# Projections, V and gate layer one unit later in TensorE's order, in the phase of the second attention

**Profile.** One profiled execution on the slowest core, in us unless ns is written; L12 is line 12 of the kernel. 1 busy time (PEld: TensorE's weight loads), 2 busy tenths in 40 slices (PEclk: granted clock), 3 DMA queues, 4 the chain that ended last, 5 costly groups with the idle time before them and its releaser, 6 DMA issues.

```text
span 426.3 us, 7793 instructions
## 1 busy us (share of the span) xinstructions
PE 369.3 (87%) x2922; PEld 254.9 (60%) x2930; DVE 291.3 (68%) x592; ACT 225.4 (53%) x455; POOL 165.3 (39%) x254
## 2 busy tenths in 40 slices
PE   3888798989869988999899989998798997969852
PEld 2764475767556756677667766776466653646431
DVE  7246559655694579688878887796969546497450
ACT  1712147217714774875577557756654776506520
POOL 1770102214402362726273626354503525614530
PEclk9979599999997999999999999999999999999885
DMA  7997000414342433335242616071501241320010
GB/s 234 254 275 215 7 8 1 114 37 111 78 129 59 104 102 74 80 84 143 58 104 61 174 29 149 13 202 38 127 1 52 62 102 51 103 94 6 2 50 25
DMA packets 34361, 38.47 MB, mean 90 GB/s; under 512 B 6988, under 2 KB 29900, under 8 KB 34324
## 3 DMA queue, kind: packets, MB, share of 16 engines
q1 hardware_dynamic: 31268, 28.80, 27.3%
q0 software_dynamic: 3056, 9.18, 7.3%
HBM read 9.35 MB, written 2.10 MB: 27 GB/s over the span
## 4 chain that ended last, share of the span: by engine, by line
PE 61%; DVE 21%; ACT 6%; issue 6%; DMA 3%; SPq 1%; POOL 1%; DVEq 0%; ACTq 0%; POOLq 0%
PE side L987 12%; PE weighed L1196 9%; PE side L1110 7%; PE scoreT L1158 6%; PE side L976 5%; PE score L1128 5%; DVE nmaxB L791 5%; PE scoreT L1176 3%; PE score L1144 3%; DVE invA L843 3%; PE scoreT L976 3%; ACT prob L477 3%; DVE nmaxA L791 2%; PE side L1290 2%; PE score L1141 2%
## 5 line engine op out<-in xcount | busy, mean ns | idle before, releaser
L477 ACT ACTIVATE prob<-scoreT 128x512 f32<-128x512 f32 x224 | 131.3, 599 | 105.1 <-PE scoreT L1176 64.7
L791 DVE TENSOR_REDUCE nmaxA<-score 128x2 f32<-128x512 f32 x128 | 85.8, 685 | 49.8 <-PE score L1128 48.9
L791 DVE TENSOR_REDUCE nmaxB<-score 128x2 f32<-128x512 f32 (+1 forms) x96 | 65.0, 684 | 23.7 <-PE score L1144 22.6
L341 POOL TENSOR_SCALAR_AFFINE_SELECT prob<-prob 128x256 f32<-128x256 f32 (+1 forms) x96 | 46.0, 485 | 79.4 <-ACT prob L477 78.0
L1128 PE MATMUL score<-KA,QA 96*128 96x256 bf16 x256 | 49.7, 277 | 6.9 <-DVE nmaxA L791 6.2
L1158 PE MATMUL scoreT<-QA,KA 98*128 98x256 bf16 x256 | 48.9, 274 | 3.4 <-ACT prob L477 3.4
L987 PE MATMUL side<-oA,w2qk 128*128 128x256 f32 x128 | 36.4, 412 | 10.8 <-DVE oA L874 10.7
L351 POOL TENSOR_TENSOR rA<-fA,partA 128x512 f32<-128x512 f32 x16 | 18.5, 1156 | 58.3 <-ACT partA L463 58.3
L987 PE MATMUL side<-x,w_wqk 128*128 128x256 f32 x128 | 33.6, 395 | 6.9 <-DMA x<-xT_in 6.9
L1176 PE MATMUL scoreT<-QB,KB 98*128 98x256 bf16 (+1 forms) x256 | 37.1, 249 | 2.0 <-ACT prob L477 1.7
L1158 PEld LDWEIGHTS scoreT<-QA,KA 98*128 98x128 bf16 x256 | 21.7, 98 | 28.4 <-issue 10.4
(11 more groups left out here) (175 smaller groups left out, 612.4 us busy)
## 6 DMA issues: line engine op xcount, KB each, us to landing
KA<-partA SPq DMA_DIRECT2D x40, 128.0 KB, 3.0
QA<-partA SPq DMA_DIRECT2D x40, 128.0 KB, 3.8
KB<-partB SPq DMA_DIRECT2D x40, 128.0 KB, 2.5
QB<-partB SPq DMA_DIRECT2D x40, 128.0 KB, 2.5
x<-xT_in POOLq DMA_DIRECT2D x8, 256.0 KB, 8.3
xres<-xo_in POOLq DMA_DIRECT2D x6, 256.0 KB, 5.6
y_out_dram<-ybuf POOLq DMA_DIRECT2D x5, 256.0 KB, 4.7
QA<-partA POOLq DMA_DIRECT2D x8, 128.0 KB, 3.0
```

The source lines that it names most:

```text
L341: pool.affine_select(out=block, in_=block, compare_op=ALU.is_ge, fill=0.0, base=0, pattern=[[0, 2 if i < 4 else 4], [1, P]], channel_multi ...
L477: act.activation(prob[unit % 2][:, at:at + 2 * S], scoreT[k % 2][:], ACT.Exp, scale=SCALE).then_inc(t_exp[n], 1)
L791: dve.tensor_reduce(to, score[k % 2][:].rearrange("p (h s) -> p h s", s=cols), AX.X, ALU.max, negate=True).then_inc(s_max[n], 1)
```

**Starting point.**

- median of 3 runs: 423.96 us (423.07 to 424.12)
- profiled execution: 427.99 us, span 426.3 us
- PE (TensorE) busy: 369.3 us (87%)
- DVE (VectorE) busy: 291.3 us (68%)
- ACT (ScalarE) busy: 225.4 us (53%)
- POOL (GpSimd) busy: 165.3 us (39%)
- one B phase, 235.70 to 248.50 us (12.80 us): PE 11.61, DVE 11.65, ACT 6.20 us busy, granted clock 1.00
- the same, 248.50 to 256.00 us (7.50 us): PE 7.46, DVE 5.45, ACT 5.30 us busy, granted clock 1.00
- chain that ended last: PE 61%, DVE 21%, ACT 6%, issue 6%, DMA 3%

**Computes.**

```python
# x: (8, 256, 256), 16 heads of 16; for each of the 8 batches:
def first(x, c):                        # attention A, not causal, gated
    q, k, v = heads(x @ Wqkv.T + bqkv)
    attn = softmax(q @ k.T / 4)
    coh = sigmoid(tanh(concat(x, c) @ Wc1.T + bc1) @ Wc2.T + bc2)   # the gate
    mod = attn * coh
    mod = mod / (mod.sum(-1) + 1e-8)
    mod = 0.79 * mod + 0.21 * field(c)  # a softmax over positions
    return (mod @ v) @ Wout.T + bout

def second(h):                          # attention B, causal
    q, k, v = heads(h @ Win.T + bin)
    return softmax(where(j > i, -inf, q @ k.T / 4)) @ v @ Wo.T + bo

x = x + second(first(x, c))
x = x + ffn(quaternion_filter(x))       # linear, folded into one matrix here
```

**Change tried.** In the B phase the hidden layer moves from units 2 and 3 to 3 and 4, V from 4 and 5 to 5 and 6, the four halves of the projections from 7 to 10 to 8 to 11. At unit 11 the last one stands behind the weighing. ScalarE evicts the hidden layer after unit 5 in place of 4, the first projection after 10 in place of 9, and its split, the second eviction and the second split all follow the exponential of unit 11. The code behind the loop, for the last batch, is as it was.

```diff
--- before.py
+++ after.py
@@ -590,16 +590,15 @@
                         exps_b(s - 2, k)
                     if k == 1 and there(s):
                         take_even("A", s, 1)
-                    if k == 4 and s >= 0 and there(s + 1):
+                    if k == 5 and s >= 0 and there(s + 1):
                         gate_hidden(s + 1)
                     if k == 8 and there(s - 2):
                         take_even("B", s - 2, 0)
                     if there(s):
-                        if k == 9:
+                        if k == 10:
                             store_qk("B", s, 0)
-                        if k == 10:
+                        if k == 11:
                             split_high("B", s, 0)
-                        if k == 11:
                             store_qk("B", s, 1)
                             split_high("B", s, 1)
 
@@ -1404,10 +1403,10 @@
                     if s == -1 and k in (1, 2, 3, 4):
                         spectral(0, k - 1)
                     if s >= 0 and there(s + 1):
-                        if k in (2, 3):
-                            hidden(s + 1, k - 2)
-                        if k in (4, 5):
-                            values_a(s + 1, k - 4)
+                        if k in (3, 4):
+                            hidden(s + 1, k - 3)
+                        if k in (5, 6):
+                            values_a(s + 1, k - 5)
                     if s == 0:
                         if k == 4:
                             rotated()
@@ -1416,10 +1415,10 @@
                     if there(s - 2) and k in (5, 7, 11):
                         weigh("B", s - 2, {5: 0, 7: 1, 11: 2}[k])
                     if there(s):
-                        if k in (7, 8):
-                            project_b(s, 0, k - 7)
-                        if k in (9, 10):
-                            project_b(s, 1, k - 9)
+                        if k in (8, 9):
+                            project_b(s, 0, k - 8)
+                        if k in (10, 11):
+                            project_b(s, 1, k - 10)
                     if k == 11 and s >= 0 and there(s + 1):
                         gate_logits(s + 1)
```

**Effect.** New time over old: 0.9855, so faster.

The changed kernel took 418.04 us (median of 6 runs, 417.5 to 420.33) against 424.04 us of before (6 runs, 421.69 to 425.2): a ratio of 0.9855, 95% interval 0.9817 to 0.9893, or 6.1 us (4.5 to 7.8 us) less. It is faster, and by twice what was forecast.

The account below looks back on a forecast made before the run. TensorE was taken to bind the phase mostly, VectorE its middle. Score unit's 0.56 us, plus V's eviction, less ScalarE's cost: about 0.5 us a step, 6 times is 3.0 us; 424.0 minus 3.0 is 421.0 us, range 418.8 to 424.3 us.

Parts of the forecast that it names:

- VectorE's chain keeps its length, so the first projection still starts near 248.4 us: Mid B phase: no instruction is taken away, so VectorE, busy 11.65 of 12.80 us, delivers oA no earlier.
- the unit of scores between weighing and projection: Between seventh weighing and first projection: one score unit fills TensorE's wait, leaving one less behind; gain 0.56 us.
- the shorter wait for V's eviction: Around the projections in the B phase: may add 0.1 to 0.2 us of gain.
- the loss at ScalarE: At the phase's end: second eviction and split right ahead of the first and the gate's exponentials cost 0.1 to 0.2 us.
- The early steps, counted half: The two early of seven steps lack the second attention's exponentials, so each counted half, making 6 times 0.5 us.
- The rival, ScalarE's evictions holding back the gate: Phase end: last projection's eviction delays exponentials and gate, some 0.8 against 0.56 us a step; about 425.7 us; slower 0.12.

**Why the forecast had the direction and half the size.**

**The main cause.** TensorE waited for oA (the normalised output of the first attention, made by VectorE) in the middle of each B phase, and this wait is gone: 10.7 us in the kernel before, 1.5 us after. Each full B phase is 0.97 us shorter (19.72 to 18.75 us), and this is made of two separate parts. With hidden layer and V alone one unit later a full phase took 19.17 us (0.54 us less before the first projection); with the projections alone one unit later it took 19.29 us (0.43 us less behind it). Both together give the 0.97 us.

**The step that failed: "VectorE's chain keeps its length, so the first projection still starts near 248.4 us".** It was read off a busy share (11.65 of 12.80 us), as if a busy engine couldn't be made faster by the order of another one. The chain became 0.54 us shorter, 10.21 to 9.67 us from the transpose of the first attention's maxima to the projection. Of this, 0.18 us is the earlier start of the gate's product (scores came earlier, as unit 2 no longer holds the hidden layer), 0.24 us its duration (0.64 to 0.40 us) and 0.16 us that of the denominator product (0.57 to 0.41 us); these make 0.58 us, of which 0.56 us reach oA and 0.54 us the projection. That moving the layers causes it is shown: with them alone it is 9.67 us to the projection, with the projections alone 10.22 us. That the two durations fell because GpSimd is no longer active at that moment rests on the traces: in six of them the gate's product took 0.63 or 0.64 us in the 15 cases that started with 0.36 us of a masking instruction left, and 0.40 to 0.43 us in the 33 others, among them all of the steps 0 and 1, in which no masking runs yet. A kernel with GpSimd's masking made small was not tried.

**Right: the unit of scores between weighing and projection, but with a term missing.** The forecast was 0.56 us from one unit less behind the first projection, 0.1 to 0.2 us more from the shorter wait for V's eviction, and 0.1 to 0.2 us lost at ScalarE, thus about 0.5 us. It measured 0.43 us. V's eviction gave 0.20 us (3.11 to 2.91 us from the first half projection to the third), and the loss at ScalarE is there as described: the wait of the transpose for the gate's exponential grew from 0.33 to 0.43 us. But from the third half projection to that transpose the phase became only 0.23 us shorter (6.40 to 6.17 us), not by the 0.56 us of the unit less the 0.10 us of that wait. So another 0.23 us were lost in TensorE's own sequence there, which the forecast didn't have. That the sum came close to 0.5 us is in part luck.

**The early steps, counted half, were mis-sized.** The forecast gave steps 0 and 1 together 0.5 us; the traces show 1.52 and 1.73 us, and the kernel with the change in these two steps alone was 3.4 us faster (2.2 to 4.6 us). In step 0, all of it at the full clock, the setup products of the output weights stand between the moved pieces, and both the first projection and VectorE's setup copies come earlier. In step 1 the first projection starts 9.47 us after the transpose either way, because the wait for oA (2.69 us, now 0.44 us) turned into one for the maxima of unit 6 (1.75 us). What is saved there lies behind it, and most of it is clock: TensorE was busy 15.73 us in this phase before and 14.52 us after with the same matmuls, at a mean granted clock of 0.83 and 0.91. That is 1.21 of the 1.73 us; the order gave the other 0.52 us.

**The rival, ScalarE's evictions holding back the gate, did not come.** It needed 0.8 us of extra waiting a step; 0.10 us came.

In sum: full steps 5 times 0.97 against 5 times 0.5 us, early steps 3.25 against 0.5 us, 8.1 us in the profiled pair in place of 3.0. So 2.35 us of the miss lie in the full steps and 2.75 us in the early ones, where 1.2 us of them are clock. The timed runs show 6.1 us (4.5 to 7.8 us), and the profiled pair lies just above that. How large the clock's part is in a timed run can't be told: the kernel before took 427.2 us at a mean granted clock of 0.952 and 421.5 to 421.8 us at 0.968 in 31 runs, and an A phase of three of the kernels took 1.5 to 3.0 us longer in a stretch at the lower clock. For the same reason the timed runs can't show that the parts add up: layers and projections alone make 3.7 us, late and early steps alone 7.3 us, against 6.1 us for the whole. That rests on the traces' full B phases, which repeat within 0.01 us.

**What to carry to other kernels.**

When an engine waits for another in the middle of a software pipeline, ask not only what can fill the wait but what the first engine puts ahead of the data that the second one is waiting for: taking long pieces out of the units in which the chain starts gave 0.54 us, the filler 0.43 us. A busy share near one does not make a chain incompressible; look at the durations of the same instruction across steps, and where they differ (0.40 and 0.64 us here), at what another engine does at that moment. Units of setup work hung into the same loop move with an edit and have to be counted apart.

**What the runs showed of the hardware.**

**VectorE and GpSimd.** A product of two SBUF operands (128x256, float32) took 0.40 us alone and 0.64 us when it started 0.27 us into a masking instruction of GpSimd (start 242.67 us, 0.64 us long). A VectorE instruction of the same size with one operand in PSUM was not longer beside such a masking instruction: 0.46 us at 234.15 us with GpSimd from 234.12 us on, and 0.47 us at 241.86 us in the kernel before, with none. GpSimd is held up too. In the changed kernel a masking instruction that started together with such a product took 0.68 us, and the next of its size 0.41 us:

```profile
240.71 0.68 POOL L341 TENSOR_SCALAR_AFFINE_SELECT prob<-prob 128x256 f32<-128x256 f32 x1 [0.80 <-ACT prob L477]
240.72 0.41 DVE L868 TENSOR_TENSOR numA<-numA,denA 128x256 f32<-128x256 f32 x1
...
242.36 0.41 POOL L341 TENSOR_SCALAR_AFFINE_SELECT prob<-prob 128x256 f32<-128x256 f32 x1 [0.97 <-ACT prob L477]
```

The Trainium skill, page "SBUF — State Buffer", section "Who interferes with whom", says that a VectorE instruction with two SBUF inputs contends with a GpSimd instruction that reads SBUF, and one with at most one SBUF input, outside VectorE's 2-port modes, does not. By that, the traces agree on which instructions suffer. The page's section "Summary: rules for kernel authors" also has the second one blocked until the first is done; here the product ended at 243.58 us, where 0.40 us after GpSimd's end (243.31 us) would be 243.71 us. The extra time does follow what the masking had left, 0.13 to 0.14 us short of it each time: 0.24 us with 0.37 us left, 0.16 us with 0.29 us left (the denominator product), 0.02 us with 0.16 us left (the same product in the last batch). That fits blocking with an end that comes somewhat before the recorded one, but GpSimd's spans are rough, so this does not decide.

**The granted clock.** The same wait for oA in step 1, 2.69 us, came with two different outcomes in two profiled executions. The columns are those of the windows above. Before, the wait and what follows:

```profile
124.20:126.90 2.70, 0.02 (x1) 0.03 (x1) 2.62 (x9) 0.00 (x0) 0.00 (x0) 0.86 0.36 98
126.90:130.00 3.10, 3.10 (x9) 2.35 (x10) 1.65 (x4) 0.00 (x0) 0.00 (x0) 0.50 0.00 0
```

With hidden layer and V alone one unit later:

```profile
121.40:124.10 2.70, 0.07 (x1) 0.00 (x0) 2.62 (x9) 0.00 (x0) 0.00 (x0) 1.00 0.13 38
124.10:127.20 3.10, 2.99 (x15) 2.12 (x16) 2.87 (x7) 0.52 (x2) 0.00 (x0) 1.00 0.00 0
```

Before, the clock fell from 1.00 to its lower level (1.2 GHz) at the end of the wait, and the four products of the first projection took 2.05 us; with the layers alone it stayed at 1.00 (2.4 GHz), and they took 1.10 us. So the wait by itself does not settle it. Nor does a shorter one prevent it: with the whole change, where waits of 1.75 and 0.44 us stand in place of the 2.69 us, these products took 2.04 us, but the next four 1.30 us against 1.92 us before. Mean clocks over the 36 to 38 us around it were 0.91 in the two kernels with step 1 as before, 0.95 in the three with the projections moved in step 1, and 1.00 with the layers alone. What decides between them stays open.
